# Attention and gated feed-forward in eight cores: edge rows filled by GpSimd straight from the input, q and k weights in two parts, matmuls on zeros at the start, another order of steps

### What does this kernel compute?

```python
x = L0_attn_x                                  # 32 x 512 x 256, f32
q, k, v = split(x @ Wqkv)                      # 16 heads of 16
logits = q k^T / 4 + slope[h] * (j - i)        # causal: -inf for j > i
attn = softmax(logits) @ v @ Wout
x = layernorm(x + attn)
gate, up = x @ wg.T, x @ wu.T                  # w = int32 / 127, hidden 768
h = silu(gate) * up
out = layernorm(x + h @ wd.T)
```

### What was edited?

It has five parts. The edge rows of both buffers are filled by two pairs of DMAs from GpSimd's queue, directly from the input; they were copied from the input to a DRAM buffer and from there into SBUF by SyncE's queue. The small DMA that puts zeros into the low maximum row is no longer part of the gather of q, but a step of its own (`reset`), from a DRAM tensor of zeros, and only for units 2 and up. The q and k weights come in four DMAs, two for even units and two for odd ones, and for the even ones ScalarE makes hi while VectorE makes lo; a projection waits for each operand only at the matmul that needs it. TensorE first does 11 bf16 matmuls on a tile of zeros into a bank that nothing reads before it is written again. The five strings and the banks are new ones.

```diff
-        "ppvvpfffffpffmffffssfmfssfsffvffpsspsmassfaaspsf...
+        "ppppvffffvfffmffffsfmsfsffssffsvsfmpfsasfsappasv...
-        "fggfggmxwmxmggurrummsggiuxmusmggiuumsmigguummggsiuusmiumggumsimuormusiouusiorooooo"))
+        "ggggxmmwmgzgxmuumsggzxuumrimszggiuummsuzggurmimgsgziumugusgzmiummsiurumosiuousiroooooo"))
...
+WARM_MATMULS = 11
...
-            sync.dma_start(raw_qkv[:, :, 0:2 * dim], w_qkv[:, 0:2 * dim].rearrange("(k p) n -> p k n", p=P)).then_inc(s_qk_in, 16)
-            sync.dma_start(edge_copy[0], edge_rows[0]).then_inc(s_edge_copied[0], 16)
-            sync.dma_start(raw_qkv[:, :, 2 * dim:3 * dim], ...).then_inc(s_v_in, 16)
+            for parity in range(2):
+                for c in range(kd):
+                    sync.dma_start(raw_qkv[:, c, 0:2 * dim].rearrange("p (s h n) -> p s h n", s=2, h=2)[:, :, parity, :],
+                                   w_qkv[c * P:(c + 1) * P, 0:2 * dim].rearrange(...)[:, :, parity, :]).then_inc(s_qk_in[parity], 16)
             sync.dma_start(half_squares, squares[:, P:]).then_inc(s_const, 16)
             sync.dma_start(ident[:, :], squares[:, 0:P]).then_inc(s_ident, 16)
+            sync.dma_start(zeros, edge_rows[0, 0, :, EDGE_ROWS - 2, :, :]).then_inc(s_zeros, 16)
+            sync.dma_start(raw_qkv[:, :, 2 * dim:3 * dim], ...).then_inc(s_v_in, 16)
             sync.dma_start(raw_out, ...).then_inc(s_out_in, 16)
-            sync.dma_start(edge_copy[1], edge_rows[1]).then_inc(s_edge_copied[1], 16)
...
-                elif kind == "fill_edges":       # SyncE
-                    e.wait_ge(s_edge_copied[z], 16)
-                    for rows, side in ((q_rows[z], 0), (k_rows[z], 1)):
-                        e.ride(sync.dma_start, rows[3::4, :, :].bitcast(F32),
-                                       edge_copy[z, side].rearrange("s e p t -> (s e) p t")).then_inc(s_edge[z], 16)
+                elif kind == "reset":            # SyncE
+                    e.wait_ge(s_scores, n_scores["scores", u - 2, 2 * TILES - 1])
+                    e.wait_ge(s_zeros, 16)
+                    e.ride(sync.dma_start, q_rows[u % 2][MAX_LO_ROW::HALF, :, :].bitcast(F32), zeros).then_inc(s_reset[u % 2], 16)
...
-                    if side == 0:                # gather, SyncE
-                        e.wait_ge(s_edge[z], 16 * edge_fills)
-                        e.ride(sync.dma_start, rows[MAX_LO_ROW::HALF, :, :].bitcast(F32), edge_copy[z, 0, :, EDGE_ROWS - 2, :, :]).then_inc(s_gathered[z][side], 16)
...
+            tensor.wait_ge(s_warm, 1)            # TensorE, ahead of all steps
+            for _ in range(WARM_MATMULS):
+                mm(pairs[BANKS // 2 - 1][:, 1, :], warm_rows[:, 0:P], warm_rows[:, :], True, True)
...
-                    e.wait_ge(s_hi, n_hi["split_hi", "x", u // 2, 1])       # project, TensorE
-                    e.wait_ge(*weights_split(u % 2 * 2 + side))
+                    part = u % 2 * 2 + side
+                    e.wait_ge(*((s_split_w_hi, part + 1) if part < EARLY_W_PARTS else weights_split(part)))
                     for n, (w, xx, c) in enumerate(terms):
+                        e.wait_ge(s_hi, n_hi["split_hi", "x", u // 2, c])
+                        if w is wqkv_lo:
+                            e.wait_ge(*weights_split(part))
...
+                elif kind == "split_w_hi":       # ScalarE
+                    e.wait_ge(s_qk_in[0], 16 * kd)
+                    e.ride(scalar.activation, hi, raw, ACT.Copy).then_inc(s_split_w_hi, 1)
...
+            vector.memset(warm_rows[:, :], 0.0).then_inc(s_warm, 1)         # VectorE, first
...
-                    e.wait_ge(s_qk_in, 16)                                  # split_w, VectorE
-                    e.ride(vector.tensor_copy, hi, raw).then_inc(s_split_w, 1)
-                    e.wait_ge(s_split_w, 2 * part + 1)
+                    e.wait_ge(s_split_w_hi, part + 1)
                     e.ride(vector.tensor_tensor, lo, raw, hi.bitcast(F32), ALU.subtract).then_inc(s_split_w, 1)
...
+                if kind == "fill_edges":         # GpSimd
+                    if z:
+                        e.wait_ge(s_gathered[0][1], 16 * gathers[1])
+                    else:
+                        e.wait_ge(s_x[kd - 1], 16)
+                    for rows, side in ((q_rows[z], 0), (k_rows[z], 1)):
+                        e.ride(pool.dma_start, rows[3::4, :, :], edge_rows[z, side].rearrange("s e p t -> (s e) p t")).then_inc(s_edge[z], 16)
```

More of the change, by code:

```diff
@@ L47 @@
     pe=dict(p="project", v="values", f="first", m="max_row", s="scores", a="pv", o="out", t="x1", g="gate_up", d="down"),
-    act=dict(x="split_hi x", p="split_hi project", m="split_hi max_row", t="split_hi x1", v="values_out", e="exp", a="pv_copy", n="attn_hi", h="tanh", u="h_hi"),
+    act=dict(x="split_hi x", p="split_hi project", m="split_hi max_row", t="split_hi x1", v="values_out", e="exp", a="pv_copy", n="attn_hi", h="tanh", u="h_hi", w="split_w_hi"),
     dve=dict(x="split_lo x", p="split_lo project", m="split_lo max_row", t="split_lo x1", w="split_w", k="masks", y="as_float", r="row_max", c="combine", i="recip", b="residual1", j="stats1", h="silu", d="residual2", q="stats2"),
-    pool=dict(w="split_late_w", s="select", i="divide", n="attn_lo", j="norm1", u="h_lo", q="norm2"),
@@ L51 @@
-    sp=dict(x="load_x", r="load_residual", w="load_ffn_weights", f="fill_edges", g="gather", m="store_max", u="unpack", s="send_recip", i="fetch_recip", o="store_out"))
+    pool=dict(w="split_late_w", s="select", i="divide", n="attn_lo", j="norm1", u="h_lo", q="norm2", f="fill_edges"),
+    sp=dict(x="load_x", r="load_residual", w="load_ffn_weights", g="gather", m="store_max", u="unpack", s="send_recip", i="fetch_recip", o="store_out", z="reset"))
 ORDERS = dict(
     pe=(
-        "ppvvpfffffpffmffffssfmfssfsffvffpsspsmassfaaspsfsavmffssffsfssffmpfsassafsafassmpsfpfvfsfafssamsfsvfsfas"
-        "ffassffmpfsfpfsassmfassfaffsafssosfmfsfvffpsfspsfmpssfofsaafaasftssfpmvaffstfssafgmfssosffogsgasfsafgfmg"
-        "sgtfffgsgsfggmtggdagsfgosfasfdsggsfassomaggssgsssgagsggstgtaaadggggdggggogogggdttggggdggggggdggd"),
+        "ppppvffffvfffmffffsfmsfsffssffsvsfmpfsasfsappasvmsafssffsfsfsssffpmafsaasfsafspsfmpfsfvsffsasfmfassffsaf"
+        "sasmpvffsaffspfsamfssfssfoffspamafsffsfvfsfpsfsomsfsafssafsvssptmpsaffsasftfafsasfssffggogmgafasffogssff"
+        "ggfsfgmgdsgtsgmgtasfasfdggssfasgfsasfsggmgososssagsggsaagaggttdgggggdgggogogdggttgggdggggggdgggd"),
@@ L57 @@
     act=(
-        "xxppvpvpmeemxxeeevpeepmeeeaeeepamveeeeempeexeeaxemeaeppnveeemeeaveeaeempenpeemeaeexxeaeeemeveepempeenaep"
-        "aeteempnveteeamheeuehehueueahmhehuunhehuehmhhttnuuuuhuehuheaeehuheueemuahuheeeeheuhuhehhetatanuuuuhuhhuh"
-        "huuhnhuuuuhhhhhuttuuuhuhuhhhuuhuhuhuhuhhuuhuhuuu"),
+        "xxwwppppvvmxemxeeeeeemvepeapepeevmaeeeeeempeexexeeaaemppeveeemaeeeenmepaveenpxexmaeeeepmeaeevepeemeeenae"
+        "eevpemtepeaenteaeeehhumhuhaehueuehhueuhmhnueuhehmuuhtuueatehnuheeheueaeuehmhhuueeeheeehuhahahnttuuuuhuhh"
@@ L61 @@
+        "hunhhuuuuuhhhhuhuhuuuttuhuhhhuuuhhuhuuhhhuhuuhuhuu"),
     dve=(
-        "xxwwppkprrrrrpcrmrrrrcrrmrxxrrcrrrpyympyyyryyyrcpmrrrrrcrmriprxrrcxmrpprrrrcimrrrrrcrmrprrprcimrrrrxrcxb"
-        "rmrrrrcrjprmpirbrjrcprtrimprrtrcrmrhbrrjbhhrcjrrmhhrrrcihhrhmhhhttdqhrhhrrdqhrcbhjmbjhhihhhhhttidhqhhhhd"
-        "qhhbjbjhhhhhdttqhhhhhdqhhhhhhdqhhdq"),
+        "xxwwppkpprrrrrcrrmrrrrcrmxrrrxcrrrmrpyrcppyymrrrrrycrrimyprxrxrycyrmpyrprrrcrmirrrrcpmrrrrrcipmrrxrbxrrc"
+        "pmjrrrrrrciprmrrbjrcpmtrrprrrtirrrchbhmhjhrrcrbhrrhrjimrhhdchhqhmhtrrtdhhrrhqrchhmbjhihbhhjhhittdqhhhhdh"
@@ L65 @@
+        "hqhhbjbhjhhhdtthhqhhhhhdhqhdhhhhqdq"),
     pool=(
-        "wwwwsssssssssssssssssssssssssinsssssssssisnssssssisssssjssssnjssssinsssissusjususjssuunsusinuuuusuuqsssu"
-        "sussjjsssususuusqsinuuuuuuqiunuuuuujjquuuuuuquuuuuuquuuuuuqq"),
+        "fwwwwfssssssssssssssssssssssssssssisssssnisssnssssjsssissjssnssssssisssssnssjsiuusuuuujusunssuusuuisssss"
+        "qnsussuqsjssussusuijunuuuuuuiqnuuuuuujjuuuuuuqquuuuuuquuuuuuqq"),
     sp=(
-        "fggfggmxwmxmggurrummsggiuxmusmggiuumsmigguummggsiuusmiumggumsimuormusiouusiorooooo"))
+        "ggggxmmwmgzgxmuumsggzxuumrimszggiuummsuzggurmimgsgziumugusgzmiummsiurumosiuousiroooooo"))
@@ L70 @@
 PE_BANKS = (
-    "01234602460241620462064206420462506425062401602461214602406246042360240264303642064126402740276402640274"
-    "02740264502642056042560256205620462506240652064206720462044255064206542306420463423064306423067420746270"
-    "412646340641367405216430642641267421426017142604270146243710660245371602453716402537164025371640")
+    "06676062074021642024026402604620241702640267612462142604260246402617207640260252074602560246047260420634"
+    "63067240274206427520462406426014162042612407402674027042704624017647042704362042402642160134606426046024"
@@ L77 @@
+    "604261234614601376026205246205642052605406147024602142601061340307615032463072160037175436456042")
 H_BUFFERS = 5
@@ L140, in describe @@
         for part in range(W_PARTS):
```

(75 more changed lines are left out.)

### What did one profiled run look like?

One profiled execution on the slowest core, in us unless ns is written; L12 is line 12 of the kernel. 1 busy time (PEld: TensorE's weight loads), 2 busy tenths in 40 slices (PEclk: granted clock), 3 DMA queues, 4 the chain that ended last, 5 costly groups with the idle time before them and its releaser, 6 DMA issues.

```text
span 281.0 us, 5865 instructions; the slowest of 8 cores (274.1 to 281.0 us)
## 1 busy us (share of the span) xinstructions
PE 247.0 (88%) x2256; PEld 183.7 (65%) x2256; DVE 193.6 (69%) x343; ACT 152.3 (54%) x257; POOL 149.1 (53%) x271
## 2 busy tenths in 40 slices
PE   0586697997999969989999999899999999989990
PEld 0464366465556646457657686798777779989980
DVE  1446999547659647686975897887585518697842
ACT  3011183866586843882656757467387836534640
POOL 3540031623235441361474548628758949989785
PEclk9997959996899986997999999999999999999997
DMA  7869398362163360170062133010120121301112
GB/s 159 228 218 282 134 230 253 115 226 81 41 241 111 118 192 2 28 269 18 0 232 78 44 136 117 21 43 2 60 78 25 38 79 42 112 1 41 37 40 75
DMA packets 20364, 29.84 MB, mean 106 GB/s; under 512 B 4032, under 2 KB 10176, under 8 KB 20160
## 3 DMA queue, kind: packets, MB, share of 16 engines
q1 hardware_dynamic: 20336, 29.47, 33.1%
HBM read 12.16 MB, written 3.28 MB: 55 GB/s over the span
## 4 chain that ended last, share of the span: by engine, by line
PE 60%; DMA 17%; SPq 11%; DVE 6%; POOL 3%; issue 2%; ACT 1%; POOLq 0%; ACTq 0%; DVEq 0%
PE pair L295 60%; SPq L295 10%; DMA q_rows<-max_lo 4%; DMA k_rows<-staged_lo 4%; DVE row_max L295 4%; DMA edge_copy<-edge_rows 3%; DMA k_rows<-edge_copy 3%; POOL h_lo L295 1%; DMA recip_bounce<-small_recips 1%; DMA attn<-pv_t 1%; DVE staged_lo L295 1%; POOL results L295 1%; POOL rstd L295 0%; DVE x1t_lo L295 0%; DVE max_lo L295 0%
## 5 line engine op out<-in xcount | busy, mean ns | idle before, releaser
L295 DVE TENSOR_REDUCE row_max<-pair 128x2 f32<-128x1024 f32 (+2 forms) x80 | 95.3, 1218 | 24.5 <-PE pair L295 24.3
L295 POOL TENSOR_SCALAR_AFFINE_SELECT probs<-probs 128x256 f32<-128x256 f32 (+1 forms) x112 | 50.6, 469 | 96.6 <-ACT probs L295 95.5
L295 ACT ACTIVATE probs<-pair 128x1024 f32<-128x1024 f32 x80 | 79.4, 1023 | 27.7 <-PE pair L295 27.3
L295 PE MATMUL pair<-k_rows,q_rows 63*128 63x128 f32 (+3 forms) x256 | 41.0, 389 | 11.1 <-DMA k_rows<-staged_lo 9.0
L295 DVE SCALAR_TENSOR_TENSOR h_fulls<-h_fulls,pair 128x256 f32<-128x256 f32 x96 | 38.3, 415 | 8.2 <-ACT h_fulls L295 6.3
L295 PE MATMUL pair<-q_rows,k_rows 64*128 64x128 f32 (+3 forms) x256 | 38.4, 382 | 3.1 <-DMA q_rows<-max_lo 3.0
L295 PE MATMUL pair<-probs,v_ones 128*32 128x128 f32 (+3 forms) x512 | 40.0, 438 | 0.0
L295 PEld LDWEIGHTS pair<-k_rows,q_rows 63*128 63x128 f32 x256 | 23.8, 212 | 22.7 <-DMA k_rows<-staged_lo 10.2
L295 POOL TENSOR_TENSOR h_lo<-h_fulls,h_hi 128x256 fp32r<-128x256 f32 x48 | 34.3, 738 | 4.2 <-ACT h_hi L295 3.9
L295 PEld LDWEIGHTS pair<-q_rows,k_rows 64*128 64x128 f32 x256 | 22.0, 200 | 16.7 <-issue 7.0
L295 ACT ACTIVATE h_fulls<-pair 128x256 f32<-128x256 f32 x48 | 18.5, 385 | 18.6 <-PE pair L295 15.1
(11 more groups left out here) (72 smaller groups left out, 387.0 us busy)
## 6 DMA issues: line engine op xcount, KB each, us to landing
q_rows<-staged_hi SPq DMA_DIRECT2D x16, 256.0 KB
k_rows<-staged_hi SPq DMA_DIRECT2D x16, 256.0 KB, 2.6
xt_sb<-x_turned SPq DMA_DIRECT2D x8, 256.0 KB, 3.6
q_rows<-staged_lo SPq DMA_DIRECT2D x8, 256.0 KB
k_rows<-staged_lo SPq DMA_DIRECT2D x8, 256.0 KB, 3.3
attn<-pv_t SPq DMA_DIRECT2D x16, 128.0 KB
x<-x SPq DMA_DIRECT2D x4, 512.0 KB, 4.5
recips<-recip_bounce SPq DMA_DIRECT2D x8, 256.0 KB
```

What stands on the lines that cost most here:

```text
L295: made = issue(*args, **kw)
```

### What were the times without the change?

| what | value |
|---|---|
| time, median of 3 runs | 282.39 us (278.8 to 282.55) |
| the profiled execution's own time | 282.53 us |
| its span on the slowest core, core 6 | 281.0 us |
| spans of the eight cores | 274.1 to 281.0 us |
| mean granted TensorE clock | 0.945 on core 6, 0.957 to 0.969 on the others |
| PE busy | 247.0 us (88%) |
| DVE busy | 193.6 us (69%) |
| ACT busy | 152.3 us (54%) |
| POOL busy | 149.1 us (53%) |

### Did it help?

The kernel now needs 3.7% less time.

| | before | after |
|---|---|---|
| time, median | 281.27 us (4 runs, 278.8 to 282.55) | 270.36 us (4 runs, 268.83 to 270.77) |
| ratio, 95% interval | | 0.9627, 0.9555 to 0.9699 |
| profiled execution, time and span | 282.53, 281.0 us | 270.77, 269.2 us |
| spans of the eight cores | 274.1 to 281.0 us | 265.9 to 269.2 us |
| PE busy | 247.0 us | 243.1 us, 4.65 of them on zeros |

The kernel is 3.7% faster, 10.9 us by the medians where 7 were forecast. The kernel before was measured anew beside each set of experiments and then had medians of 279.92 and 279.42 us, over 13 executions each, so times from different sets can be off against each other by one or two microseconds.

A forecast was written before the change was run, and what follows sets the result against it. TensorE was taken to bound the kernel once it has work, busy 247 of 281 us. From 282.4 us, 5 us of the start and 2 us of order came off, giving 275.4 us, 8 times in 10 within 271 to 279.5 us.

The forecast's parts named there:

- the edge rows' way through a DRAM copy holds up the first logits: First 24 us: direct fill lets the gather of k issue at 16.74 instead of 18.93 us, without a zeros DMA; about 2.8 us.
- the first projection starts at about 8 us: At the start: half the weight bytes and only hi needed, so about 8 instead of 10.46 us, 2.5 us sooner.
- the first logits come 5.9 us sooner: End of the start: 6.9 us summed gain, less about 1 us for edges, x and weights sharing the DMA engines.
- 5 us of the start reach the end: Behind the first logits: row maxima on VectorE pace TensorE for a while, so 5 of the 6 us reach the end.
- the first matmuls at half rate cost 1.6 us which zeros bring back: First projection: eight matmuls start 0.43 us apart, later ones 0.23; zeros beforehand save 8 x 0.2 = 1.6 us.
- the order as a whole is worth 2 us: Unit 0's maximum stores go ahead of feed-forward weights, where TensorE waited 3.0 and 2.9 us; order as a whole 2 us.
- The feared slowdown: Middle: waits for gathers, maxima and exp grow by 8 us, giving 283 us or slightly more; slower by over 2% had 0.05.

### Why was the prediction right in its direction and too small?

**The main cause.** The change gives 10.9 us (281.27 to 270.36 us, ratio 0.9627), and it takes two things together: another order of steps, and an earlier start, which passes to the end in full only with that order. The new strings and banks alone made the kernel 275.67 us against 279.92 us (ratio 0.9823, 1.8% faster); all else alone, in the old order, 277.78 us (0.9909, 0.9%). The two add up to 2.7%, and both together gave 3.7%. By these ratios the surplus is hardly larger than its uncertainty. The spans of all eight cores, averaged over a set's executions, show it more plainly: 275.3 us before (275.0 in another set), 272.7 with the order alone, 272.3 with the other parts alone, 267.4 with both, that is 2.6 and 3.0 us apart and 7.9 together. The slowest core gained more, 10.9 us, also because the cores now lie closer together (274.1 to 281.0 us before, 265.9 to 269.2 after).

| kernel | first logits | 10th exp ends | from there to the end | ratio to before | mean span |
|---|---|---|---|---|---|
| before, slowest core | 23.6 us | 54.2 us | 226.8 us | 1 | 275.3 us |
| before, core 0 | 23.5 us | 52.8 us | 221.3 us | | |
| new parts, old order | 21.7 us | 52.9 us | 223.2 us | 0.9909 | 272.3 us |
| old parts, new order | 24.4 us | 58.7 us | 215.5 us | 0.9823 | 272.7 us |
| after, edge rows by copy | 25.1 us | 59.5 us | 216.3 us | 0.9882 | 274.4 us |
| after, weights as before | 21.7 us | 56.2 us | 215.8 us | 0.9818 | 270.0 us |
| after, no zeros | 20.1 us | 54.2 us | 215.5 us | 0.9652 | 267.9 us |
| after | 19.4 us | 53.8 us | 215.4 us | 0.9627 | 267.4 us |

"Parts" are everything in the change but the strings and banks. The times inside a row are those of the slowest core of the profiled execution, unless a core is named; the mean span is that of all eight cores over the executions of a set. The last five rows, all with the new order, have 215.4 to 216.3 us behind the 10th exp whatever the start did. So in this order a microsecond at the start is one at the end.

**What the forecast time was counted from.** It was 7 us off a base of 282.4 us, the median of three executions. With a fourth the base was 281.27 us, and in two later sets 279.92 and 279.42 us. Of the 5.0 us between the forecast 275.4 and the measured 270.36 us, 1.1 us is this base and 3.9 us a gain that was put too small; against the later sets the gain is 9.1 to 9.6 us.

**That the edge rows' way through a DRAM copy holds up the first logits: right, and worth more than said.** Forecast were about 2.8 us. With the copy put back into the kernel after, it took 277.55 us, 7.2 us more. Not all of that is the copy's own price: with the new order and all old parts the kernel took 275.67 us, 1.9 us less than with the copy alone put back. The forecast counted how much later SyncE issues the gather of k. It left out what the fills do to the transfers behind them: with the copy back, the last part of q's gather landed 7.16 us after its issue instead of 3.55 us. That this is because 0.5 MB of fills is in flight beside it is likely but not shown apart. The direct fills themselves aren't faster, they only lack the copy in front; the first two are these (KB, us from issue to landing):

```profile
q_rows<-edge_rows POOLq DMA_DIRECT2D x1, 256.0 KB, 6.2
k_rows<-edge_rows POOLq DMA_DIRECT2D x1, 256.0 KB, 7.6
```

Before, the copy took 8.77 us and the fill of `k_rows` behind it 7.14 us. The Trainium skill, page "DMA: Bandwidth & Descriptors", section "Anatomy of one DMA — SWDGE (gpsimd) path", puts a fixed cost on each DMA that GpSimd issues, most of it the confirmation that the last byte has landed. No run here shows that cost apart from the transfer, nor whether the DMAs that SyncE issued paid it.

**That the first projection starts at about 8 us: right.** It started at 8.09 us. With the q and k weights fetched and split as before, the kernel took 273.78 us, 3.4 us more than the kernel after by the medians of two sets of runs (5.4 us by their ratios, 2.6 us by the mean spans).

**That the first logits come 5.9 us sooner: too much.** They came 4.2 us sooner on the slowest core, 19.36 instead of 23.59 us, and 4.5 us in the mean of the eight cores. The new string has four projections and one of v ahead of them, and that of v waited 1.99 us for its bank.

**That 5 us of the start reach the end: right in the new order, wrong in the old one.** With the new order in place, the new start took the time from 275.67 to 270.36 us, 5.3 us. That this meets the forecast is partly luck: less arrived at the first logits than forecast, and nothing was lost behind them, where 1 us had been taken off. In the old order the new start gave 2.1 us: TensorE stood 4.5 us before the projection of v, whose weights now come later. The forecast treated the start and the order as independent terms.

**That the first matmuls at half rate cost 1.6 us which zeros bring back: not shown at the end.** The real matmuls did start at the fast rate, 0.70 us a pair instead of 1.22 us. Without the zeros the kernel took 271.28 us against 270.36 us, with intervals that overlap, and the first logits of the eight cores came at 19.3 us in the mean either way, though the first projection started 0.4 us sooner in the execution without zeros. Behind them stands a stretch where VectorE's row maxima pace TensorE: it waited 4.4 us for them between 24 and 60 us.

**That the order as a whole is worth 2 us: the step that failed.** The order alone gave 4.3 us (279.92 to 275.67), and on top of the new parts 7.4 us (277.78 to 270.36), since it is also what lets the start through; by the mean spans it was 2.6 and 4.9 us. The forecast looked at waits for a stored maximum (3.0 us) and for row maxima (2.9 us). The first did vanish, but waits for row maxima grew to 6.2 us. A larger item in the same list of before was passed over:

```profile
PE pair L295 <- DMA k_rows<-staged_lo: 9.0, 4, 3.5
```

Of these four waits for the gather of k, 5.5 us lay behind the first logits. They fell to 0.4 us in all. A wait can also cost more than its length. On the slowest core before, waits of 1.8 us for a maximum near 66 us, and of 2.4 and 1.6 us for k near 103 and 126 us, came with stretches at half the clock: the granted clock is 0.83 in the mean from 60 to 80 us and 0.84 from 100 to 130 us. Behind the first of them the stretch reads (from:to and length in us, busy times, then the granted clock):

```profile
66.00:72.60 6.60, 6.23 (x36) 4.63 (x37) 4.87 (x7) 3.23 (x4) 1.58 (x4) 0.50 0.01 2
```

Bf16 matmuls on zeros put into just these three waits of the kernel before brought it to 1.00 on all eight cores, and the time from 279.42 to 277.58 us (ratio 0.9932, 0.9903 to 0.9961). So some 2 us of what the order gives can be clock, on the cores that set the time; the kernel after has 1.00 from 60 to 255 us on every core. The Trainium skill, page "TensorE: Matmul & The Clock Gate", section "What's actually happening", says that "the default state is throttled, and activity releases the throttle"; by that rule, filling the waits with activity should hold the clock, and the traces agree.

**What stays open.** The 5.9 us by which the part behind the 10th exp is shorter than on core 0 before, one of its two shortest cores (221.3 to 215.4 us), are mostly not removed waiting. TensorE's busy time in it fell by 5.3 us, from 207.0 us in 1995 matmuls to 201.7 us in 1974, since the new order does 18 more real matmuls ahead of that mark; its idle time fell by 0.6 us only. The waits for k are 3.0 us shorter there (3.4 against 0.4 us), but waits for exp (1.6 us) are new, and the last stretch has 0.8 us more of idle time. So the split at the 10th exp overstates what the order does later and understates what it does before; the totals above don't depend on it. Which letters of the new strings give the gain was not tried.

**The feared slowdown did not come.** It was to be longer waits in the middle. Between the 10th and the 80th exp tile no wait of TensorE is longer than 0.5 us on the slowest core of the kernel after.

### What carries over to other kernels?

Judge an order of steps together with the parts it was found with, since either half alone can give half or less (here 1.8% and 0.9% of 3.7%). In the list of waits, leave out no large item, and look at those of one or two microseconds in stretches where TensorE is otherwise full, on the slowest core: each can bring a stretch at half clock with it, which other cores of the same execution don't show. Where a DMA chain holds up the start, look also at how late the transfers behind it land, not only at the time of its own links. When a mark cuts the span in two, count the work on each side of it before comparing the halves. And count a forecast from more than three executions: here the base alone was off by 1 to 3 us.

### What did the runs show of the hardware that was not expected?

- Cores with the same program differ in whether the clock falls behind a wait, and the length of the wait alone doesn't tell which. The waits for a maximum near 66 us were 1.8 and 2.1 us on cores 6 and 3, the two with the longest spans (281.0 and 278.1 us), with a granted clock of 0.50 behind them, and 0.2 to 0.7 us on the others. But a wait of 2.1 us for k near 102 us on core 4 had no fall behind it, while one of 2.0 us near 98 us on core 0 did (0.59 from 100 to 104 us). Core 4, waits from 98 to 106 us and the stretch around them:

```profile
PE pair L295 <- DMA k_rows<-staged_lo: 2.1, 1, 2.1
```

```profile
98.00:108.00 10.00, 7.93 (x83) 5.10 (x81) 6.96 (x9) 5.29 (x8) 3.98 (x8) 1.00 0.36 123
```

- Adding 16 matmuls on zeros in three waits narrowed the spread of the eight spans from 6.9 to 2.9 us.
- The zeros at the start gave the fast rate on some cores only. In the kernel after, the first pair of matmuls took 0.70 us on core 2 after a wait of 1.56 us, but 1.19 us on core 0 after 2.30 us. With the weights as before it took 0.70 us on core 4 after a wait of 3.3 us and 1.19 us on core 1 after 3.86 us.
- In the kernel after, the clock is at half from 30 to 40 us, behind a stretch in which PE was busy half of the time (2.03 of 4 us). VectorE is the full engine in both:

```profile
26.00:30.00 4.00, 2.03 (x29) 1.41 (x29) 4.00 (x6) 0.90 (x2) 0.00 (x0) 1.00 0.31 103
30.00:40.00 10.00, 7.68 (x61) 5.79 (x63) 9.54 (x13) 5.61 (x7) 2.35 (x5) 0.50 0.25 68
```
